# All 128 partitions in the last product down of each expert block, and another order of work in the shared expert

## The diff under test

The last product of each block takes all 128 rows of the low activations and of the weight tile in place of 48. In the shared expert the last chunk's products down are cut in two: those of the first two of three features for all four tiles of tokens, and then those of the third feature, behind the last split. Tables move the rounding and splitting of rows and of expert weights and the routing of the last chunk to other steps, and the zeroing of padding rows from ScalarE's queue to SyncE's.

```diff
@@ -180,8 +180,8 @@
     (7, 5): [("xh", 0)], (7, 7): [("hi", 4)],
 }
 POST_ACT = {
-    -1: [("h", 2, 0), ("h", 2, 1), ("xh", 1)], 0: [("ta", 3, 0), ("ta", 3, 1), ("exp", 2)], 3: [("hi", 5)], 5: [("xh", 2), ("h", 3, 0), ("h", 3, 1)], 6: [("exp", 3)], 8: [("hi", 6)], 10: [("xh", 3)],
-    11: [("hi", 7), ("pads", 10, 16)], 13: [("hi", 8)], 15: [("hi", 9)], 17: [("hi", 10)],
+    -1: [("h", 2, 0), ("h", 2, 1), ("xh", 1)], 0: [("ta", 3, 0), ("ta", 3, 1), ("exp", 2)], 3: [("hi", 5)], 5: [("h", 3, 0), ("h", 3, 1), ("xh", 2)], 6: [("exp", 3)], 8: [("hi", 6), ("xh", 3)], 11: [("hi", 7)],
+    13: [("hi", 8)], 15: [("hi", 9)], 18: [("hi", 10)],
 }
 LATE_POOL = {
     (0, 4): [("setup",)], (3, 4): [("const",)], (0, 5): [("pads",)],
@@ -216,15 +216,15 @@
     -1: [("norm", 15), ("xl", 1)], 0: [("soft", 2)], 0.5: [("route", 2, 1, 24)],
     1.5: [("route", 2, 24, 30), ("res", 3, 0), ("res", 3, 1)] + [
         (what, 3, t) for what in ("stats", "aggr") for t in range(TPC)],
-    2.5: [("rows", 3, t) for t in range(TPC)], 5: [("xl", 2)], 6: [("soft", 3)], 7: [("route", 3, 1, 24)],
-    7.5: [("route", 3, 24, 30), ("tot",)], 9: [("lo", 5)], 10: [("xl", 3)], 11.5: [("tab",)], 12: [("lo", 6)], 14: [("lo", 7)],
-    16: [("lo", 8)],
+    2.5: [("rows", 3, t) for t in range(TPC)], 5: [("xl", 2)], 6: [("soft", 3)], 6.5: [("route", 3, 1, 12)],
+    7: [("route", 3, 12, 24)], 7.5: [("route", 3, 24, 30), ("tot",)], 9: [("xl", 3)], 10: [("lo", 5)], 11.5: [("tab",)],
+    12: [("lo", 6)], 14: [("lo", 7)], 16: [("lo", 8)], 18: [("lo", 9)],
 }
 
 EARLY_LOADS = {6: (3, 4, 5), 7: (6,)}
 POST_SP = {
     -1: [("store", 2), ("load", 7)], 2: [("turned", 2)], 6: [("store", 3)], 7: [("turned", 3)], 9: [("load", 8), ("load", 9)],
-    11: [("pads", 0, 10)], 12: [("load", 10)],
+    11: [("pads", 0, 16)], 12: [("load", 10)],
 }
 
 LAST_OUT = 5
@@ -286,8 +286,8 @@
 PLACE_STEPS = ((5, 6.0), (6, 2.0), (8, -11.0), (14, 1.0))
 assert all(PLACE[NSH + e] == NSH + e + sum(d for first, d in PLACE_STEPS if e >= first) for e in range(NE))
 BLOCK_ACT = {s: [("hi", 11 + i)] for i, s in enumerate((1, 3, 5, 7, 9, 11, 12))}
-BLOCK_DVE = {0: [("lo", 9)], 2: [("lo", 10)]}
-BLOCK_POOL = {3 + 2 * i: [("lo", 11 + i)] for i in range(7)}
+BLOCK_DVE = {1: [("lo", 10)]}
+BLOCK_POOL = {s: [("lo", 11 + i)] for i, s in enumerate((2, 4, 6, 8, 10, 12, 13))}
 
 BLOCK_SP = {3: [("load", 11), ("load", 12)], 4: [("load", 13)], 5: [("load", 14)], 6: [("load", 15)], 7: [("load", 16)],
             8: [("load", 17)]}
@@ -2182,22 +2182,38 @@
                                                    stop=(k == KH - 1 and m == 2))
                 ins.then_inc(s_ps, 1)
 
+            def down_parts(c, i, u, features):
+
+                one = c == NC - 1
+                tokens = slice((2 * i + u) * P, (2 * i + u + 1) * P)
+                for f in features:
+                    n, at, w = FEATS[f], (FC * c + f) % AHR, KH * SUP + f * H
+                    for m, (a, first) in enumerate(((s_ah, w), (s_ah, SHW + w), (s_al, w))):
+                        ins = nc.tensor.matmul(s_out[i][:, u * H:(u + 1) * H], a[at][0:n, tokens], Wsh[0:n, first:first + H],
+                                               start=(f == 0 and m == 0 and not (one and u)),
+                                               stop=(f == FC - 1 and m == 2 and (u == 1 or not one)), skip_group_check=one)
+                return ins
+
             def s_down_tiles(c, i):
+                last = c == NC - 1
                 if i == 0:
-                    pe.wait_ge(s_low, FC * (c + 1))
-                if c:
+                    pe.wait_ge(s_low, FC * (c + 1) - last)
+                if c and not (last and i):
                     pe.wait_ge(s_gated, 2 * (c - 1) + i + 1)
                 elif i:
                     was_read(pe, ("out", 2 * NIT - 1))
                 else:
                     was_read(pe, ("px", 2))
+                if last and i == 0:
+
+                    for k in range(2):
+                        if k:
+                            pe.wait_ge(s_gated, 2 * (c - 1) + k + 1)
+                        for u in range(2):
+                            down_parts(c, k, u, range(FC - 1))
+                    pe.wait_ge(s_low, FC * (c + 1))
                 for u in range(2):
-                    tokens = slice((2 * i + u) * P, (2 * i + u + 1) * P)
-                    for f, n in enumerate(FEATS):
-                        at, w = (FC * c + f) % AHR, KH * SUP + f * H
-                        for m, (a, first) in enumerate(((s_ah, w), (s_ah, SHW + w), (s_al, w))):
-                            ins = nc.tensor.matmul(s_out[i][:, u * H:(u + 1) * H], a[at][0:n, tokens], Wsh[0:n, first:first + H],
-                                                   start=(f == 0 and m == 0), stop=(f == FC - 1 and m == 2))
+                    ins = down_parts(c, i, u, range(FC - 1 if last else 0, FC))
                 ins.then_inc(s_down, 1)
 
             def turn_unit(u):
@@ -2220,9 +2236,9 @@
 
             expert = {}
 
-            def words(b, first, n, rows=P):
-
-                return W[0:rows, bass.ds(expert[b] + NSH, 1), first:first + n].rearrange("p a n -> p (a n)")
+            def words(b, first, n):
+
+                return W[:, bass.ds(expert[b] + NSH, 1), first:first + n].rearrange("p a n -> p (a n)")
 
             def up_unit(u):
                 pe.wait_ge(xl_done, u + 1)
@@ -2268,8 +2284,8 @@
                 nc.tensor.matmul(out_u, ah[u % 2][:, m], words(u, HIW + UPW, H), start=False, stop=False)
                 nc.tensor.matmul(out_u, ah[u % 2][:, tl], words(u, 2 * HIW, H), start=False, stop=False)
                 nc.tensor.matmul(out_u, al[u % 2][:, m], words(u, UPW, H), start=False, stop=False)
-                nc.tensor.matmul(out_u, al[u % 2][0:TAIL, tl], words(u, 2 * HIW, H, TAIL), start=False,
-                                 stop=True).then_inc(y_ps, 1)
+
+                nc.tensor.matmul(out_u, al[u % 2][:, tl], words(u, 2 * HIW, H), start=False, stop=True).then_inc(y_ps, 1)
 
             for s in range(-1, NB + 2):
                 if 0 <= s < NB:
```

## The program it belongs to

```python
def _swiglu(h):
    g, u = jnp.split(h, 2, axis=-1)
    return jax.nn.silu(g) * u

xt = x.reshape(-1, H)                      # 2048 x 256
cw = _combine_weights(xt, gate_w)          # softmax, 2 of 4 groups, top 4 of 16
out = jnp.zeros_like(xt)
for e in range(E):
    a = _swiglu(xt @ expert_up_w[e].T)     # 256 -> 2 x 176
    out = out + cw[:, e:e + 1] * (a @ expert_down_w[e].T)
out = out + _swiglu(xt @ shared_up_w.T) @ shared_down_w.T
```

## The kernel as it stood

| what | value |
|---|---|
| time, median of 3 runs | 702.34 us (701.15 to 706.57) |
| profiled execution: time, span | 700.49 us, 697.7 us |
| busy: PE / weight loads / DVE / ACT / POOL | 88% / 58% / 73% / 54% / 47% |
| mean granted TensorE clock | 0.954 |
| PE busy from 400 to 480 us (shared expert, start of the blocks) | 65.6 of 80 us, clock 0.84 to 0.97 by stretches of 20 us |
| PE busy from 560 to 620 us (blocks) | 60.0 of 60 us, clock 1.00 |
| DVE / ACT / POOL busy from 560 to 620 us | 35.8 / 32.0 / 23.9 us |
| line 2271, the 48-row product down | x79 |

### Its profile

How to read it: one execution, slowest core, us unless ns; L and a number is a source line. 1 busy time by engine, 2 the same in 40 slices (tenths; PEclk the granted TensorE clock), 3 DMA queues, 4 the chain that set the end, 5 groups by cost and what they waited for, 6 DMA issues and landing times. The chain is left out here.

```text
span 697.7 us, 13734 instructions
## 1 busy us (share of the span) xinstructions
PE 616.6 (88%) x3946; PEld 408.1 (58%) x3946; DVE 506.1 (73%) x1458; ACT 379.5 (54%) x907; POOL 331.1 (47%) x541
## 2 busy tenths in 40 slices
PE   2949889999999999998887988869999999999866
PEld 2747433434334444442434767668788888888755
DVE  4999978888888787769566677956666555655458
ACT  4446347766667556557684353537755455555430
POOL 4535524525233127346578775707983344334400
PEclk9979979999999999999997999989999999999969
DMA  8238957724040404221151436656343333333287
GB/s 277 101 135 278 344 171 225 190 66 106 19 123 2 122 2 122 102 68 74 55 181 70 157 127 212 215 157 240 94 119 122 107 110 109 123 108 110 69 328 281
DMA packets 65019, 98.03 MB, mean 141 GB/s; under 512 B 12114, under 2 KB 49746, under 8 KB 64692
## 3 DMA queue, kind: packets, MB, share of 16 engines
q1 hardware_dynamic: 57796, 77.33, 35.8%
q0 software_dynamic: 6864, 19.01, 7.2%
q10 hardware_dynamic: 288, 0.82, 0.4%
HBM read 52.77 MB, written 42.14 MB: 136 GB/s over the span
## 5 line engine op out<-in xcount | busy, mean ns | idle before, releaser
L1274 ACT ACTIVATE Pr<-bank 128x512 f32<-128x512 f32 (+3 forms) x384 | 165.4, 495 | 95.7 <-PE bank L2023 91.7
L1128 POOL DMA_INDIRECT expert_rows<-Y,YIX x79 | 76.7, 971 | 111.4 <-DVE YIX L1806 80.8
L1395 DVE TENSOR_REDUCE mxA<-bank 128x1 f32<-128x128 f32 (+3 forms) x256 | 112.2, 484 | 21.7 <-PE bank L1919 21.6
L2023 PE MATMUL bank<-Qs,Ks 99*128 99x512 bf16 (+3 forms) x384 | 118.3, 331 | 7.7 <-ACT Pr L1274 3.9
L1919 PE MATMUL bank<-Ks,Qs 96*128 96x512 bf16 (+3 forms) x384 | 122.1, 334 | 1.9 <-DVE mxA L1395 1.3
L1112 POOL TENSOR_TENSOR tick<-ident 128x1 f32<-128x1 f32 x128 | 25.3, 197 | 153.9 <-ACT Pr L1274 153.2
L1395 DVE TENSOR_REDUCE mxB<-bank 128x1 f32<-128x512 f32 x128 | 81.6, 682 | 13.6 <-PE bank L1919 13.5
L2009 PE MATMUL bank<-Pr,Vst 128*32 128x512 f32 (+3 forms) x768 | 83.4, 507 | 4.7 <-POOL Pr L1114 4.7
L2243 PE MATMUL bank<-W,xh 128*128 x316 | 84.3, 349 | 3.1 <-issue 3.1
L1828 DVE TENSOR_TENSOR act_a<-bank,sg 128x176 f32<-128x176 f32 x79 | 27.0, 342 | 74.3 <-ACT sg L1321 74.3
L1079 POOL DMA_INDIRECT chosen_rows<-Hx,pos x64 | 68.8, 1075 | 25.1 <-issue 17.5
(11 more groups left out here) (246 smaller groups left out, 1336.9 us busy)
## 6 DMA issues: line engine op xcount, KB each, us to landing
G<-chosen_rows SPq DMA_DIRECT2D x79, 132.0 KB, 2.2
Wraw<-in_wexp SPq DMA_DIRECT2D x16, 608.0 KB, 5.3
Z<-expert_rows SPq DMA_DIRECT2D x16, 512.0 KB, 10.1
qk_parts<-AP SPq DMA_DIRECT2D x16, 384.0 KB, 5.4
Qs<-qk_parts SPq DMA_DIRECT2D x16, 384.0 KB, 4.6
Ks<-qk_parts SPq DMA_DIRECT2D x8, 768.0 KB, 9.1
qk_parts<-AP SPq DMA_DIRECT2D x16, 256.0 KB, 5.4
Vst<-Vall SPq DMA_DIRECT2D x8, 512.0 KB, 9.7
```

The lines of the kernel that those rows point to most:

```text
L1128: nc.gpsimd.indirect_dma_start(out=zd, out_offset=bass.IndirectOffsetOnAxis(ap=YIX[:, b:b + 1], axis=0), in_=Y[b % YRING], in_offset=None) ...
L1274: nc.scalar.activation(Pr[(2 * s + j // 2) % 4][:, j % 2, 0:w], ebank[p % RING][:, 0:w], ACT.Exp, scale=SCALE).then_inc(exp_done, EXP)
L1395: nc.vector.tensor_reduce(dst, mbank[u % RING][:, 0:w], AX.X, ALU.max).then_inc(m_red, 1)
L2023: nc.tensor.matmul(ebank[p % RING][:, 0:CH - q0], Ks[slot][0:NAUG, j, kt * P:(kt + 1) * P], Qs[slot][0:NAUG, qc, j, q0:CH], start=True, st ...
```

## A guess before measuring

The prediction took TensorE to bound the kernel in the block loop, busy without a gap. From 702.3 us it took 25 us for the blocks and 4 us for the shared expert, earlier rows and routing: 673 us, range 662 to 690.

## Measured

New time over old: 0.9643, so faster.

The changed kernel takes 676.96 us (median of 10 runs, 672.45 to 682.0) against 702.22 us before (10 runs): the ratio is 0.9643, with a 95% interval of 0.9605 to 0.9682. That is 25 us, or 3.6%, faster. The profiled execution took 674.52 us, with a span of 672.5 us against 697.7 us.

A forecast was written before the change was run, and what follows sets the result against it.

The forecast's parts named there:

- one term: Block loop: 128 rows in the last product down save 0.32 us a block over some 77 of 79 blocks, 25 us.
- a part might belong to the block's boundary: Block loop: if the block's first product keeps its own delay for another cause, only about 0.2 us a block goes.
- VectorE could follow in a steady block: Block loop: VectorE, idle 0.93 us in each block, keeps about 0.6 us idle in a block of 2.05 us.
- way to the other side: Block loop: delay belongs to the block boundary, weight splits stall TensorE some 5 us, about 707 us; slower by over 1%: 0.03.
- 4 us forecast: Shared expert: filling the 3.68 us wait before the last products down, plus earlier rows and routing, saves 4 us in all.
- What was forecast to come back: First block: some of the 4 us may return as a wait, a weight split standing ahead of its rows on VectorE.

## Looking back

### Why the prediction was right

The prediction was 673 us with a range of 662 to 690; the kernel took 676.96 us. The way it gave was the right one, with one term too small by 6 us and stalls of almost 10 us left out of the sum. That these two nearly cancel is luck.

- **The main cause: the 48-row product cost the overlap with its neighbours on both sides.** The prediction read this from three delays around that product: it started 0.10 us late, the next product 0.20 us late, and the pair after that took 0.11 us more, 0.41 us at most. It allowed that a part might belong to the block's boundary and took 0.32 us. With all 128 rows a steady block fell from 2.37 to 1.97 us, by 0.40 us, so nearly the whole of what the timeline showed was to be had. A kernel with 48, 64, 96 and 128 rows in successive blocks settled whose delay it was: 48 and 64 rows cost 2.37 us, 96 and 128 rows 1.97 to 1.99 us, at the same place in the loop. The 128-row product alone, put into the kernel before, took 679.4 us against 703.1 us (ratio 0.9671), which is most of the 25 us.
- **What the overlap is.** Each product has a weight load (PEld). Among a block's products down, the load of a 128-row product starts while the product ahead runs, 0.11 to 0.12 us ahead of its own product (0.03 us in the first), and these products follow at 0.11 to 0.12 us; only the second product down stands 0.2 us behind the first, before and after alike. The load of the 48-row product, and that of the product behind it, start no earlier than their products, at 562.23 and 562.53 us in the kernel before:

```profile
561.91 0.19 PEld L2270 LDWEIGHTS bank<-W,al 128*128 128x128 f32 x1
562.23 0.18 PEld L2271 LDWEIGHTS bank<-W,al 48*128 48x128 f32 x1
562.53 0.30 PEld L2243 LDWEIGHTS bank<-W,xh 128*128 128x128 f32 x2
```

  In the changed kernel, where the two products start at 565.45 and 565.56 us:

```profile
565.34 0.19 PEld L2288 LDWEIGHTS bank<-W,al 128*128 128x128 f32 x1
565.45 0.30 PEld L2259 LDWEIGHTS bank<-W,xh 128*128 128x128 f32 x2
```

  In the kernel with four counts the load of the 96-row product starts at 569.14 us, 0.11 us ahead of its product, as those of the 128-row ones do; the load of the 64-row product starts with it at 566.97 us, and that of the product behind it with that one at 567.28 us. From 520 us on the loads for 48 rows took 185 ns in the kernel before and those of the product ahead, with 128 rows, 190 ns (means of 60 each), so the 0.40 us is no slower load but lost overlap. Of the four counts measured, 64 and less have the delay, 96 and more do not. The prediction read the delay as a pipeline of weight loads that is emptied twice; the profile shows only the late loads and products, and why these loads start late was not shown.
- **What was left out of the sum: the rounding and splits of weights in the early blocks.** 78 distances between blocks times 0.40 us are 31.2 us; the blocks became only 21.7 us shorter (195.64 to 173.92 us). The prediction checked that VectorE could follow in a steady block (0.93 us idle, and indeed 0.53 us are left), but it did not price ScalarE and GpSimd in the first 17 blocks, where both also prepare the last experts' weights; stalls from weight splits stand only in its way to the other side, at 5 us. ScalarE's rounding of 1.77 us holds up the gate in seven of the first 13 blocks, which then take 2.8 to 2.9 us. GpSimd needs 2.9 us a block for scatters and splits, so faster blocks fill the four output buffers, and TensorE waits for 2.8 us at once in one place. Beyond the steady pace these 17 blocks lose 10.7 us (44.25 - 17 x 1.973); they lost 3.2 us before (43.54 - 17 x 2.373). With the rounding and splits taken out of the blocks that part of the kernel was 9.9 us shorter, 164.0 us. Most of the missing 9.5 us, 7.5 us, is therefore work that had been hidden by slower blocks.
- **The rest of it: loads of the expert numbers.** TensorE's queue reads the experts of the coming blocks into registers at the blocks 0, 32 and 64 (32 numbers, at the last 15). At 32 and 64 the distance from block to block was 1.8 us over the steady one in all before (3.56 and 2.98 us), and is 3.9 us now (4.22 and 3.63 us). That takes back 2.1 us.
- **The shared expert: 4 us forecast, 3.9 measured, but all at its end.** The prediction counted the wait of 3.68 us ahead of the last products down, their first products at half speed, and the earlier rows and routing. The last stretch, from the start of the last group of products up to the first block, fell from 15.39 us to 11.52 us. The view by windows gives its length, the busy us (and counts) of PE, PEld, DVE, ACT and POOL, then the granted clock, the DMA share and GB/s. Of the kernel before:

```profile
450.77:466.16 15.39, 10.29 (x54) 8.90 (x53) 8.44 (x16) 3.60 (x7) 0.96 (x1) 0.78 0.35 101
```

  and of the changed kernel:

```profile
451.83:463.35 11.52, 8.06 (x54) 6.69 (x53) 9.88 (x19) 3.72 (x7) 0.00 (x0) 1.00 0.59 178
```

  The products up and the wait behind them took 6.63 us and take 2.79 us; the products down took 7.11 us and take 4.86 us; from their end to the first block it was 1.65 us and is 3.87 us. Before, TensorE stood idle for 3.68 us, and behind that its first pairs down took 0.80 and 0.63 us in place of 0.40: the granted clock was 0.50 from 457.40 to 461.90 us, and 0.78 in the mean of this stretch. With the wait filled the clock is 1.00 in this stretch. It fell all the same a little later: behind the idle time ahead of the first block it was 0.50 from 464.20 to 467.60 us, in the first blocks, where it had been 1.00 before.

  Earlier rows and routing gained 2.1 us up to the product that spreads the block tables (50.95 to 48.85 us from the start of the shared expert), and lost it again. The gating product of the third chunk's last feature now stands behind a weight split, four sums and the block tables on VectorE, and TensorE waits 4.49 us for it. Behind that it ran at a clock of 0.50 from 442.60 to 447.00 us:

```profile
442.58 0.79 PE L2181 MATMUL bank<-XH,W 128*128 128x512 f32 x1 [4.49 <-DVE s_act L1770]
```

- **What was forecast to come back did.** The first block starts 3.87 us after the end of the last product down (459.48 to 463.35), where it was 1.65 us (464.51 to 466.16). 1.25 us of it is the wait for the rows' split on VectorE, which stands behind the moved weight split. Most of the rest is the first reading of expert numbers, which before had begun while the last products down still ran, and now begins after that wait: 2.21 us of idle time against 1.42 us.
- **The way to the other side** was that the delay belongs to the boundary of the block, so that only the stalls of weight splits are left, about 707 us. (That is 702 + 5; it leaves out the 4 us of the shared expert, with which it would be 703 us.) The stalls came, at 7.5 us more than before in the first 17 blocks, but the delay went with the row count.

### What to carry to other kernels

Look at the distance between starts of neighbouring products, and not at their lengths: the 48-row product here was 0.38 us long against 0.28 us of its neighbour, but it cost the overlap on both sides, 0.40 us a block, and could as well have all 128 rows. The rows added must hold zeros or harmless words; here they hold the tail's second copy, so that the product gains only low activations by low weights, a very small term. Where a loop's pace is raised, check the other engines not in a steady round but in the rounds with extra work, and by their time over the rounds that a ring of buffers spans.

### What the runs showed of the hardware

- A product with 64 rows cost the same as one with 48, and one with 96 the same as one with 128 (2.37 against 1.97 to 1.99 us a block); products of 96 rows in the shared expert's down part of the kernel before likewise stand 0.12 us apart among those of 128 (448.13 to 448.61 us).
- Reading 32 numbers into TensorE's registers left the engine idle for 1.98 us at one block of the changed kernel, and for 1.12 us at the same block before:

```profile
539.80 0.58 PE L2259 MATMUL bank<-W,xh 128*128 x2 [1.98 <-issue]
```

  From the start of the product ahead to that of the next block's first product it was 2.25 us, and 1.50 us before. The reading itself is in the trace, on PE's queue (durations in ns, then the start in us); of the changed kernel and of the kernel before:

```profile
L2252 PEldq TENSOR_LOAD <-ebt x1: 2502/2502/2502, 537.1 to 537.1; - x1
L2236 PEldq TENSOR_LOAD <-ebt x1: 2281/2281/2281, 543.5 to 543.5; - x1
```

  It took 2.50 us against 2.28 us, and began 0.4 us ahead of the block's last product down (537.55 us) against 0.9 us (544.43 us). So about 0.5 us of the growth is a later begin of the read against the products, and 0.2 us a longer read. With 48 rows put back into the changed kernel it was 2.28 us again, with 1.11 us of idle time. Why the read begins later and takes longer behind the faster blocks is left open. For 15 numbers it took 1.95 us in the changed kernel and 1.70 us before.
